# Where the routing products, the layout of the expert slots and the bias of the output projection stand

### What does this kernel compute?

```python
x = x + gnn(layernorm(x), adj, W_seq, a1, a2, W_out, b_out)   # 2048 x 512, 16 heads
#   its end: hidden = hidden @ W_out + b_out; return elu(hidden)
h = layernorm(x)
# ffn(h):
shared = silu(h @ shared_w_gate.T) * (h @ shared_w_up.T) @ shared_w_down.T   # 1408 wide
shared = shared * sigmoid(h @ shared_gate_w.T)
logits = h @ gate_w.T                                          # 16 experts
rw, sel = top_k(softmax(logits), 2);  rw = rw / rw.sum(-1)
combine[n, sel] = rw
gu = einsum('nd,edf->nef', h, w_gate_up)                       # 256 wide each
out = einsum('nef,efd,ne->nd', silu(g) * up, w_down, combine) + shared
x = x + out
```

### What was edited?

All 16 routing products leave the projection loop (the lag is 16 tiles) and stand behind the gate steps 0 to 4 of block 0, as 3, 3, 3, 3 and 4. Finding the best experts begins at step 5 instead of 2, ranks and exponentials come at step 9 instead of 6, the count at step 11, which is the first of block 1, the slots' layout at 12, the tokens' rows at 13 and 14, the marks from 15 to 18 and the token table at 19 (steps counted through both blocks; before they were 8, 9, 11 and 12, 13 to 16 and 17). The bias's high half lies in row 0 of one operand and its low half in row 32, and the constant operand has ones in both rows, so one product adds both.

```diff
--- before.py
+++ after.py
@@ -27,7 +27,7 @@
 
 HIGH_EVEN_AT, COPY_LATER_AT, COPY_FIRST_AT, HIGH_AT = 1, 2, 4, 6
 OPERAND_AT, FOLD_LATER_AT, LOW_EVEN_AT, FOLD_FIRST_AT, COUNTS_AT, LOW_AT = 1, 4, 5, 7, 8, 11
-ROUTE_LAG = 4
+ROUTE_LAG = T
 HIGH_LAG = 2
 SPLIT_AFTER = [3, 5, 7, 9]
 LOW_SPLIT_AFTER = [7, 10]
@@ -50,10 +50,9 @@
 EXTRA_BLOCK = 6
 FEW = PER_BLOCK * (EXTRA_BLOCK - FIRST_BLOCK)
 MARKS = 8
-LATE_ROUTES = [0, 0, 1, 1]
-BEST_AT, RANKS_AT, EXPS_AT, COUNT_AT = 2, 6, 6, 8
-SHARES_AT = 10
-MARK_FROM = 2
+LATE_ROUTES = [0, 0, 0, 1, 1, 1, 2, 2, 2, 3, 3, 3, 4, 4, 4, 4]
+BEST_AT, RANKS_AT, EXPS_AT, COUNT_AT, SHARES_AT, ROWS_AT = 5, 9, 9, FC, FC - 1, FC + 2
+MARK_FROM = ROWS_AT + 2
 MARK_TO = MARK_FROM - (-2 * T // MARKS)
 
 SUM_TILES = {
@@ -234,7 +233,8 @@
                 pattern=[[-P, KC], [DH, H]], channel_multiplier=-1)
             last.then_inc(diag_ready, 1)
         pool_step.settle(pool, pool.memset(keep["pass_row"][:], 0.0))
-        pool_step.settle(pool, pool.memset(keep["pass_row"][0:1, :], 1.0))
+        for row in (0, DH):
+            pool_step.settle(pool, pool.memset(keep["pass_row"][row:row + 1, :], 1.0))
 
         pool.wait_ge(x_in[2], 16)
         for j in range(T):
@@ -642,7 +642,7 @@
             act.wait_ge(w_in, 16)
             act.activation(keep["wo"][:, 0], keep["w_out_raw"][:], ACT.Copy, scale=WS).then_inc(out_high, 1)
             act.wait_ge(b_in, 16)
-            act.activation(keep["bias"][:, 0, :], keep["b_raw"][:], ACT.Copy, scale=WS).then_inc(out_high, 1)
+            act.activation(keep["bias"][:], keep["b_raw"][:], ACT.Copy, scale=WS).then_inc(out_high, 1)
             act.wait_ge(r_in, 16)
             act.activation(keep["wr"][0][:], keep["wr_raw"][:], ACT.Copy, scale=WS).then_inc(out_high, 1)
 
@@ -794,7 +794,7 @@
                     m += 1
                 if h == 1 and j == LOW_AT + 1:
                     split_out(0, keep["wo"][:, 1], keep["w_out_raw"][:], keep["wo"][:, 0])
-                    split_out(1, keep["bias"][:, 1, :], keep["b_raw"][:], keep["bias"][:, 0, :])
+                    split_out(1, keep["bias"][DH:2 * DH, :], keep["b_raw"][DH:2 * DH, :], keep["bias"][DH:2 * DH, :])
                     split_out(2, keep["wr"][1][:], keep["wr_raw"][:], keep["wr"][0][:])
                 if j == OPERAND_AT and h + 1 < H:
                     operand(h + 1)
@@ -981,9 +981,7 @@
                 for a, b in ((0, 0), (0, 1), (1, 0)):
                     pe.matmul(p_y[q][:], heads_t[:, c, t, a, :], wo[:, b, c, :], start=(n == 0), stop=False)
                     n += 1
-            for b in range(2):
-                mm = pe.matmul(p_y[q][:], pass_row[:], bias[:, b, :], start=False, stop=(b == 1))
-            mm.then_inc(projected, 1)
+            pe.matmul(p_y[q][:], pass_row[:], bias[:], start=False, stop=True).then_inc(projected, 1)
 
         pe.wait_ge(out_low, 3)
         for group in range(H // PER_GROUP):
@@ -1496,10 +1494,10 @@
                         for n, f in enumerate(LATE_ROUTES):
                             if f == now[1]:
                                 route(pe, T - ROUTE_LAG + n)
-                    if isinstance(i, int) and now == ("D", RANKS_AT) and i == 0:
+                    if isinstance(i, int) and now[0] == "D" and i * FC + now[1] == RANKS_AT:
                         ranks()
-                    if isinstance(i, int) and now[0] == "D" and i == 1 and MARK_FROM <= now[1] < MARK_TO:
-                        use_marks(now[1])
+                    if isinstance(i, int) and now[0] == "D" and MARK_FROM <= i * FC + now[1] < MARK_TO:
+                        use_marks(i * FC + now[1])
             if isinstance(i, int) and i == FIRST_BLOCK - 1:
                 turn(0, 0, 0)
         all_blocks(pe, body)
@@ -1556,7 +1554,7 @@
                        .then_inc(silu_ready, 1)
                     if zero and 4 <= f + 2 < FC:
                         split_shared(f + 2)
-                    if zero and f == EXPS_AT:
+                    if isinstance(i, int) and i * FC + f == EXPS_AT:
                         act.wait_ge(exps_in, 1)
                         act.activation(ratio[:], ratio[:], ACT.Exp).then_inc(exps_out, 1)
                         act.wait_ge(logits_ready, 1)
@@ -1712,7 +1710,6 @@
 
         def body(i, used=SLOTS):
             zero = isinstance(i, int) and i == 0
-            one = isinstance(i, int) and i == 1
             final = isinstance(i, int) and i == BLOCKS - 1
             for k, r, now in places(i):
                 s, pair = slot(i, k)
@@ -1729,23 +1726,24 @@
                     hidden_layer(i, f)
                     if zero and f + 2 < FC:
                         split_shared(f + 2)
-                    if zero and f == BEST_AT:
+                    u = i * FC + f if isinstance(i, int) else T * FC
+                    if u == BEST_AT:
                         first_logits()
-                    if zero and f in (BEST_AT, BEST_AT + 2):
-                        best((f - BEST_AT) // 2)
-                    if zero and f in (BEST_AT + 1, BEST_AT + 3):
-                        lowest((f - BEST_AT) // 2)
-                    if zero and f == COUNT_AT:
+                    if u in (BEST_AT, BEST_AT + 2):
+                        best((u - BEST_AT) // 2)
+                    if u in (BEST_AT + 1, BEST_AT + 3):
+                        lowest((u - BEST_AT) // 2)
+                    if u == COUNT_AT:
                         count_tiles()
-                    if zero and f == COUNT_AT + 1:
+                    if u == COUNT_AT + 1:
                         lay_out_slots()
-                    if zero and f == SHARES_AT:
+                    if u == SHARES_AT:
                         shares()
-                    if one and f < 2:
-                        rows(f)
-                    if one and MARK_FROM <= f < MARK_TO:
-                        mark(f)
-                    if one and f == MARK_TO:
+                    if u in (ROWS_AT, ROWS_AT + 1):
+                        rows(u - ROWS_AT)
+                    if MARK_FROM <= u < MARK_TO:
+                        mark(u)
+                    if u == MARK_TO:
                         dve.wait_ge(mark_used, MARK_TO - MARK_FROM)
                         dve.tensor_copy(tokens[:], token_table).then_inc(tokens_ready, 1)
                     for t in SUM_TILES[used].get((i, f), ()) if isinstance(i, int) else ():
@@ -1809,7 +1807,7 @@
                 fsb, _, _ = make_tools(nc, first)
                 keep["w_seq_parts"] = [fsb(f"w_seq_part{r}", [P, KC, 2 * H + D], F16) for r in range(2)]
             keep["wo"] = esb("wo", [P, 2, KC, D], F16)
-            keep["bias"] = esb("bias", [P, 2, D], F16)
+            keep["bias"] = esb("bias", [P, D], F16)
         w_all = sb("w_shared_parts", [P, FC, 2, 3, D], F16)
         keep["w_sh"] = [w_all[:, :, r] for r in range(2)]
```

### What did one profiled run look like?

The page is one execution under the profiler, slowest core; times in us unless marked ns, Lnnn a source line. Parts: engine busy times, 40 slices in busy tenths (PEclk is TensorE's granted clock), DMA queues, the critical chain, the costliest instruction groups (busy, mean ns, idle before and its releaser), DMA issues.

```text
span 1123.8 us, 31417 instructions
## 1 busy us (share of the span) xinstructions
PE 1052.2 (94%) x13144; PEld 815.8 (73%) x13144; DVE 848.4 (75%) x1455; ACT 710.0 (63%) x768; POOL 139.7 (12%) x179
## 2 busy tenths in 40 slices
PE   4899989999999999988799999999999999998997
PEld 4656989999999999943476756666666655655775
DVE  5649899999999999866888666676666666664564
ACT  3646999999999999746441056566565656653000
POOL 4000000000000000010100112222121222221730
PEclk9999999999999999999999999999999999998999
DMA  9950113131141132068653057776776767767751
GB/s 251 107 145 2 41 39 115 41 78 40 40 112 43 41 77 63 18 130 245 151 197 113 20 170 224 225 244 208 242 228 221 226 222 224 228 219 239 227 175 38
DMA packets 97870, 159.29 MB, mean 142 GB/s; under 512 B 38720, under 2 KB 38720, under 8 KB 95680
## 3 DMA queue, kind: packets, MB, share of 16 engines
q1 hardware_dynamic: 89520, 133.88, 37.6%
q0 software_dynamic: 8224, 23.60, 10.3%
HBM read 140.55 MB, written 21.10 MB: 144 GB/s over the span
## 4 chain that ended last, share of the span: by engine, by line
PE 61%; DVE 16%; ACT 12%; issue 7%; DMA 3%; SPq 1%; DVEq 0%; ACTq 0%
PE p_gate_up L1397 19%; PE p_expert_gate_up L1397 9%; PE p_down L1421 8%; ACT over L657 7%; PE acc_later L864 5%; PE p_expert_down L1397 5%; PE acc_later L867 3%; DVE own L767 3%; DVE pick L787 3%; PE p_b L263 2%; PE p_y L982 2%; DVE pick L792 2%; PE acc_first L864 2%; PE p_w L300 1%; PE p_x_turned L1431 1%
## 5 line engine op out<-in xcount | busy, mean ns | idle before, releaser
L657 ACT ACTIVATE over<-a_row,neg_b 128x2048 int8<-128x2048 f32 x172 | 332.2, 1997 | 0.0
L1397 PE MATMUL p_gate_up<-x_parts,w_shared_parts 128*128 128x256 f16 (+1 forms) x2112 | 248.8, 275 | 1.5 <-issue 1.3
L864 PE MATMUL acc_later<-g,pick 128*128 128x132 f16 x2560 | 236.0, 221 | 3.4 <-DVE pick L787 3.4
L864 PEld LDWEIGHTS acc_later<-g,pick 128*128 128x128 fp8e4 x2560 | 233.5, 99 | 3.6 <-DVE pick L787 3.6
L1397 PEld LDWEIGHTS p_gate_up<-x_parts,w_shared_parts 128*128 128x128 f16 x2112 | 207.0, 99 | 39.5 <-issue 1.6
L867 PE MATMUL acc_later<-g,mask 128*128 128x66 f16 x2560 | 235.6, 197 | 0.0
L867 PEld LDWEIGHTS acc_later<-g,mask 128*128 128x128 fp8e4 x2560 | 233.1, 98 | 0.0
L1555 ACT ACTIVATE silu<-p_gate_up 128x256 f32<-128x256 f32 x88 | 33.8, 384 | 182.7 <-PE p_gate_up L1397 182.7
L864 PE MATMUL acc_first<-g,pick 128*128 128x132 f16 x1536 | 144.0, 221 | 3.6 <-DVE pick L787 3.4
L864 PEld LDWEIGHTS acc_first<-g,pick 128*128 128x128 fp8e4 x1536 | 139.3, 98 | 6.0 <-DVE pick L787 5.1
L867 PE MATMUL acc_first<-g,mask 128*128 128x66 f16 x1536 | 143.1, 196 | 0.0
(11 more groups left out here) (200 smaller groups left out, 1355.2 us busy)
## 6 DMA issues: line engine op xcount, KB each, us to landing
w_raw<-in_w_gate_up SPq DMA_DIRECT2D x43, 1024.0 KB, 5.9
w_raw<-in_w_down SPq DMA_DIRECT2D x42, 512.0 KB, 4.6
a_row<-a_rows SPq DMA_DIRECT2D x16, 1024.0 KB, 4.8
y_rows<-y_out SPq DMA_DIRECT2D x40, 256.0 KB, 5.9
w_raw<-in_w_shared SPq DMA_DIRECT2D x11, 768.0 KB, 5.1
x<-in_x SPq DMA_DIRECT2D x8, 1024.0 KB, 7.7
mask<-in_adj_t POOLq DMA_DIRECT2D x16, 256.0 KB, 21.0
xn_rows<-rows SPq DMA_DIRECT2D x16, 256.0 KB, 2.6
```

The source lines that it names most:

```text
L657: act.activation(over[o % OVER][:], a_row[h % 2][:], ACT.Sign, scale=-1.0, bias=keep["neg_b"][:, h * T + j:h * T + j + 1]).then_inc(over_r ...
L864: of_pick = pe.matmul(out, pick[j % RING][:, t * P:(t + 1) * P].bitcast(F8), operands[:, j, 0:2 * GW], start=(j == 0 and r == 0), stop=Fal ...
L1397: mm = pe.matmul(out_ap, lhs(a, c), rhs(b, c), start=(n == 0), stop=(n == 3 * count - 1))
```

### How fast was the old version?

| what | value |
|---|---|
| median of 3 runs | 1127.97 us (1125.9 to 1129.47) |
| profiled execution | 1125.56 us, span 1123.8 us |
| PE busy over the span | 1052.2 us (94%) |
| DVE, ACT busy over the span | 848.4 us (75%), 710.0 us (63%) |
| window 500:520 | PE 16.46, DVE 11.45, ACT 10.16 us busy, granted clock 0.83, DMA share 0.94 |
| window 540:560 | PE 14.11, DVE 15.60, ACT 9.96 us busy, granted clock 0.92, DMA share 0.72 |
| window 560:580 | PE 20.00, DVE 15.28, ACT 5.65 us busy, granted clock 0.91, DMA share 0.75 |

### What happened to the run time?

Faster: a run takes 0.99% less time than it did.

The kernel after took 1116.54 us (median of 4; 1114.23 to 1118.12) against 1127.32 us (median of 4) before: a ratio of 0.9901, 95% interval 0.9877 to 0.9925, so 10.8 us faster. The first three runs of the kernel after, the number that the metric asks for, have a median of 1116.44 us. The profiled executions are 1114.23 us with a span of 1112.4 and 1125.56 us with a span of 1123.8, 11.4 us apart; that of the kernel after is the fastest of its four. In later rounds the same two kernels stood at 1116.40 and 1126.68 us.

The account below looks back on a forecast made before the run. Ahead of the feed-forward, VectorE's work per tile (about 3.3 us) and ScalarE's weight wait were to become the limit, later TensorE; 4 + 3.9 - 3.1 + 2, less about 0.5, is 6.3 us: 1121.7 us, range 1116.5 to 1126.3.

Parts of the forecast that it names:

- The sum for the stretch up to block 2: From the projection to block 2: 4 + 3.9 - 3.1 + 2, less about 0.5, is 6.3 us gained.
- the row pipeline: Normalised rows made between attention heads and feed-forward part, ending with the last row's low half; to end 4 us earlier.
- The other way that was thought possible: Row pipeline gains nothing, DMA being 94% busy; block 2 waits 5 us for its gather: 1131 us; slower by over 0.3%: 0.06.
- ScalarE's in-order wait for a weight piece: Between attention heads and feed-forward part: this wait, ending at 510.5 us, stays and helps limit the rows.
- The bias product was called off the path: In the projection: the shorter bias product, about 0.2 us for each of 16 tiles, gains nothing.
- The first down product: Start of the feed-forward: with all routing products behind the first steps, it gains about 3.9 us more.
- Ten routing products in steps 2 to 4: In block 0, where TensorE has no idle: ten products of some 0.31 us each cost 3.1 us.
- A lower clock after the pause: At the first down product: a lower clock after TensorE's pause costs about 0.5 us.
- The layout in block 1: Laying out slots away from weight splits removes TensorE's 2.16 us wait at 605 us; counted as 2 us.
- The token table's later step: Table two steps, about 8 us, later; the first gather still lands some 2 us before TensorE turns it.
- After that TensorE is the bound, so what is gained arrives at the end: From block 2 on: TensorE limits the kernel, so the 6.3 us gained before arrive unchanged.

### Why the prediction had the side right and the gain too small

The main cause of the 10.8 us is that TensorE, in the stretch from the output projection to block 1, no longer waits for row DMAs, has less to do per tile and misses one wait for VectorE: the first down product of the feed-forward part starts at 554.43 us instead of 564.46, and 7.7 us of that are left where block 2 starts (643.28 us instead of 650.97). Three parts of like size make these 7.7, read at that place as they were added one by one: the bias by one product alone brings 2.2 us (648.75), the layout in block 1 with it another 2.5 (646.25, the kernel after with only the routing products put back), and the routing products out of the projection the last 3.0. These are readings of one profile each, and two profiles of the kernel after differ by 0.73 us there; another order would share them out otherwise. The rest, 3.6 us in the profiled executions and 2 to 3 in the medians, arises behind a branch near 1015 us: with the branch taken out of both kernels they are 8.2 us apart (1119.02 and 1110.83), and from block 2 to the last down product they need the same 457.4 us.

The prediction was 6.3 us (1121.7), with 1116.5 to 1126.3 as its range; the median of four, 1116.54, lies on its lower edge and that of the first three, 1116.44, below it. Two steps failed most. The sum for the stretch up to block 2 came to 6.3 us and 7.7 were read, as the row pipeline's gain was mis-sized and the bias put at nothing. And what was gained there was to arrive unchanged at the end, but 3.6 us more came behind the branch, for which the sum had no term. The other way that was thought possible, no gain in the row pipeline and a 5 us wait of block 2 for its gathered rows, did not come in either half. Step by step:

- The row pipeline was to end 4 us earlier. It ended 6.2 us earlier: the last normalised row's low float16 half was written at 558.31 us before (557.62 + 0.69) and at 552.09 after (551.40 + 0.69). This term was mis-sized. The 3.3 us per tile that I took for VectorE's work was TensorE's own pace in the kernel before, where it waited for no row (3.32 us, of which 0.3 was the routing product and 0.2 the second bias product). VectorE alone needs 3.1 us, as the starts of one of its operations in two following tiles of the kernel after show. With the routing products gone and two bias products kept, the last low half was written at 553.03 us, so 5.3 of the 6.2 us come without the shorter bias. ScalarE's in-order wait for a weight piece was to stay, and did: it ended at 510.50 us before and 509.96 after.

```profile
539.45 0.69 DVE L1040 SCALAR_TENSOR_TENSOR above<-below,above 128x512 f32<-128x512 f32 x1
...
542.56 0.69 DVE L1040 SCALAR_TENSOR_TENSOR above<-below,above 128x512 f32<-128x512 f32 x1
```

- The bias product was called off the path. That step was wrong. Alone, with everything else as before, it takes the kernel from 1126.47 to 1122.23 us; 2.2 us of the profiled difference lie before block 2. With the routing products gone as well it is worth 2.5 us (1118.88 with two bias products, 1116.40 with one), but only 0.7 to 1.4 of that before block 2 (against the two profiles of the kernel after), since VectorE then sets the pace. The two parts of the change overlap there, and their gains don't add up.
- The first down product no longer follows the late routing products but VectorE's first hidden layer. That was to give 3.9 us and gave 3.8 (10.03 less 6.22).
- Ten routing products in steps 2 to 4 were to cost 3.1 us. Their steps grew by 0.92, 0.91 and 1.20 us, 3.0 in all.
- A lower clock after the pause was put at 0.5 us. It cost 1.7: the first down product took 2.74 us instead of 1.46 and the next gate product 3.19 instead of 2.78, in a window of granted clock 0.83. Filling 3.6 us of the pause with 16 products left the first at 2.74 us and the second at 3.06.
- The layout in block 1 was to give 2 us. It gave 2.3: with the routing products back in the projection the stretch from the first down product to block 2 is 84.2 us, against 86.5 before. The token table's later step was to leave the first gather 2 us of slack, and no wait arose: GpSimd issued that gather at 635.61 us after and 635.48 before, and TensorE's first turn of block 2, now at 643.28 us, waits for nothing that the profile shows.
- These terms make 6.2 + 3.8 - 3.0 - 1.7 + 2.3 = 7.6 us, against 7.69 read.
- "After that TensorE is the bound, so what is gained arrives at the end" held up to the branch (372.48 us from block 2 to the restart, 372.58 before), and then more arrived than had been gained. That step was wrong. TensorE pauses about 2.6 us at the branch, restarts, and pauses once more. With 16 bias products less the place of this second pause lies 16 matmuls later, and the pause there was 0.36 and 0.91 us instead of 1.33 before. With 16 unrelated products added to the kernel after it moved back to the old place and took 2.37 us; with two bias products it took 2.92. In all five profiles TensorE goes on 4.6 to 5.5 us after its restart, so the pause is shorter the later it reaches the place. What follows depends on the clock too: 0.73 in the ten microseconds from 1020 in the kernel before, 1.00 in both profiles of the kernel after, 0.83 with the bias alone and with the routing products back. Of the 3.57 us between 91.79 and 88.22, the second pause makes 0.97 (1.33 less 0.36) and the slower products the other 2.6. What decides the clock there is not settled; the other executions of the kernel after are 2 to 4 us longer at a lower mean clock (0.986 to 0.988) than the profiled ones (0.991 and 0.992), and where they lose it was not recorded.

The Trainium skill, Runtime: NRT & Kernel Launch, section Instruction fetch mechanics, has an engine's instructions arrive in blocks of 256 and says that "Branching breaks sequential prefetch". The traces agree: a pause of 2.2 to 2.7 us stands at the branch in all seven profiles of kernels that have it and in neither of the two without it, and the second pause moves with the number of instructions ahead. The DMA view of these traces adds to it. Two packets of 16 KB on an instruction queue start near the branch in each of the seven. The first starts about where the pause begins, 2.3 to 3.1 us before the restart (in the kernel after near 1013.3 us, in the kernel before near 1021.1). The second starts 2.0 to 3.4 us behind the restart (near 1018.3 and 1025.7), and where there is a second pause, TensorE goes on 2.1 to 2.6 us after that. In the two kernels without the branch no such packet starts from 3 us ahead of the same product to 4 us behind it. Which engine's instructions a packet holds the profile does not say. That the wait is long because the DMA engines are full at that time is argued only: from 1015 to 1023 us of the kernel after, the hardware queue's packets take 101.0% of the 16 engines' time, the 2 MB of zeros for unused slots among them.

### What carries over to other kernels?

When an engine paces a loop only between its waits, compare its tile-to-tile time in the unwaited stretches with the sum of work of the next engine: here 3.32 against 3.1 us, so 0.2 us of TensorE work per tile was on the path although the waits looked larger. Parts of a change that feed the same path should be priced together, in order, since the second finds less to take (the bias product: 2.2 us alone before block 2, 0.7 to 1.4 after the other part). A change far ahead of a branch can move what happens behind it: here 16 matmuls more or fewer changed a pause between 0.36 and 2.92 us. To compare schedules, compare landmarks ahead of the branch, or both kernels with the branch taken out, and more than one execution of each: single landmarks here moved by 0.7 to 2.9 us between executions whose code is the same up to there.

### What did the runs show of the hardware beyond expectation?

- Taking out one branch in front of the last two blocks is worth 7.5 us to the kernel before and 5.6 us to the kernel after, more than the pause of 2.6 us at the branch. In the kernel before, the second pause (1.33 us) and slower products behind the restart (2.6 us) come on top of it. In the profiled executions the stretch from block 2 to the last down product shrinks by 6.95 and 3.24 us.
- Sixteen matmuls more or fewer near 500 to 550 us move a pause at 1020 us by exactly 16 matmuls, and change it between 0.36 and 2.92 us. What stays nearly the same is when TensorE goes on, 4.6 to 5.5 us after its restart.
- A down product after 6.30 us of idle ran at the lower clock (2.74 us for what takes 1.46). After 3.6 us of products and 2.82 us of idle it took the same 2.74.
